# Moving the second clips of tiles 11 to 13 and the rests of the biases on VectorE, and the second units' passes on ScalarE

### What does this kernel compute?

```python
# 16 heads over 64 keys per batch; the weights of the attention are folded together ahead of the tiles
x = x + tanh(g_xattn) * attention(layernorm(x), ctx)      # scores, softmax, mix with values

def bit_linear(x, w, b):
    scale_x = 127.0 / clip(max(abs(x), axis=-1), 1e-05)
    x_dq = clip(round(x * scale_x), -128, 127) / scale_x
    gamma_w = clip(mean(abs(w)), 1e-05)
    w_dq = clip(round(w / gamma_w), -1, 1) * gamma_w      # ternary weights
    return x_dq @ w_dq.T + b

h = layernorm(x)
x = x + tanh(g_ffn) * bit_linear(silu(bit_linear(h, gate_w, gate_b)) * bit_linear(h, val_w, val_b), out_w, out_b)
```

### Which lines change?

The second clip of the units of tiles 11, 12 and 13 is taken from the end of its own step on VectorE to the middle of the next, between the two maxima and behind the statistics. The second rounding of the same units is taken on ScalarE from the end of its own step to the next, ahead of the exponential. The two `bias_rest` go from the ends of steps 11 and 12 to behind the low parts of the probabilities in steps 12 and 14. For tiles 4 to 10, 14 and 15 nothing moves.

```diff
 ScalarE, attend(t, s)
                 if t == 3:
                     sums(3, 1)
+                if NM * TB <= t <= NT - 2:
+                    tern(t - 1, 1)
                 if t == NT - 1:
                     x_integers(0, 0, 0)
                 act.wait_ge(a_sub, t + 1)
...
                 if TB <= t < NT - 1:
                     tern(t, 0)
-                    if t < NT - 2:
+                    if t < NM * TB - 1:
                         tern(t, 1)
 VectorE, attend(t, s), between the two maxima (half == 0)
                             dve.wait_ge(a_xn, NT)
                             for part in range(3):
                                 x_stats(0, 0, part)
+                        if NM * TB <= t <= NT - 2:
+                            clip(t - 1, 1)
...
                 if t:
                     prob_low(t - 1, 1 - s)
+                if t in (NM * TB, NT - 2):
+                    bias_rest(t // (NT - 2))
...
-                if TB <= t < NT - 2:
+                if TB <= t < NM * TB - 1:
                     clip(t, 1)
-                if t in (NM * TB - 1, NM * TB):
-                    bias_rest(t - NM * TB + 1)
```

### What does the profiler show before the change?

One profiled execution on the slowest core, in us unless ns is written; L12 is line 12 of the kernel. 1 busy time (PEld: TensorE's weight loads), 2 busy tenths in 40 slices (PEclk: granted clock), 3 DMA queues, 4 the chain that ended last, 5 costly groups with the idle time before them and its releaser, 6 DMA issues.

```text
span 474.3 us, 7117 instructions
## 1 busy us (share of the span) xinstructions
PE 461.9 (97%) x2342; PEld 227.3 (48%) x2342; DVE 391.8 (83%) x725; ACT 298.4 (63%) x426; POOL 125.0 (26%) x199
## 2 busy tenths in 40 slices
PE   7997999999999999999998999999999999999996
PEld 6775784444344445444543444344444444444442
DVE  2378777668968989999999988999998988888783
ACT  3665997775666888888876647454654445554440
POOL 0000000002222222222222221344444444443510
PEclk9999999999999999999999999999999999999999
DMA  8997000047699999999869945233434444333444
GB/s 256 336 391 326 1 0 1 18 160 265 164 283 229 246 315 266 247 246 270 188 147 202 217 128 78 59 64 63 109 82 92 90 91 91 81 80 82 103 68 111
DMA packets 124606, 74.06 MB, mean 156 GB/s; under 512 B 100384, under 2 KB 107040, under 8 KB 124064
## 3 DMA queue, kind: packets, MB, share of 16 engines
q1 hardware_dynamic: 123744, 73.36, 61.4%
q10 hardware_dynamic: 832, 0.33, 0.3%
HBM read 45.61 MB, written 4.19 MB: 105 GB/s over the span
## 4 chain that ended last, share of the span: by engine, by line
PE 70%; DVE 15%; ACT 6%; DMA 3%; SPq 3%; issue 2%; POOL 0%; ACTq 0%; DVEq 0%; POOLq 0%
PE B L1008 24%; PE B L1033 12%; PE B L917 7%; PE B L947 7%; PE B L890 6%; DVE RA L1198 5%; PE B L859 4%; ACT RA L615 2%; PE B L1000 2%; DVE RA L1190 2%; DVE ssum L1282 2%; SPq L333 2%; DMA RA<-L_ffn_gate_w 1%; PE B L844 1%; ACT RA L622 1%
## 5 line engine op out<-in xcount | busy, mean ns | idle before, releaser
L1008 PE MATMUL B<-GA,RA 128*128 128x512 bf16 x512 | 116.4, 380 | 0.0
L917 PE MATMUL B<-GA,RA 128*128 128x512 f16 x384 | 86.1, 379 | 1.7 <-DVE RA L1270 1.7
L947 PE MATMUL B<-VA,RA 128*128 128x512 f16 x384 | 85.5, 379 | 0.3 <-DMA RA<-RA 0.2
L1008 PEld LDWEIGHTS B<-GA,RA 128*128 128x128 bf16 x512 | 47.3, 98 | 60.2 <-issue 7.5
L731 ACT ACTIVATE GA<-B,unscale 128x512 f32<-128x512 f32 x64 | 43.1, 685 | 28.5 <-PE B L1008 27.1
L1033 PE MATMUL B<-VA 128*128 128x512 bf16 x256 | 59.8, 379 | 1.0 <-DVE XA L1389 1.0
L917 PEld LDWEIGHTS B<-GA,RA 128*128 128x128 f16 x384 | 37.1, 98 | 48.7 <-issue 5.6
L947 PEld LDWEIGHTS B<-VA,RA 128*128 128x128 f16 x384 | 37.1, 98 | 44.5 <-issue 1.6
L1341 DVE SCALAR_TENSOR_TENSOR VA<-B,unscale,GA 128x512 f32<-128x512 f32 x64 | 47.0, 747 | 13.0 <-PE B L1008 10.6
L446 POOL TENSOR_TENSOR RA<-RA,rsum 128x1024 f32<-128x1024 f32 x16 | 34.8, 2177 | 85.3 <-DVE rsum L1286 85.3
L1033 PEld LDWEIGHTS B<-VA 128*128 128x128 bf16 x256 | 24.9, 98 | 31.5 <-DVE XA L1389 1.5
(11 more groups left out here) (134 smaller groups left out, 669.0 us busy)
## 6 DMA issues: line engine op xcount, KB each, us to landing
RA<-L_ffn_gate_w SPq DMA_DIRECT2D x16, 512.0 KB, 4.5
RA<-L_ffn_out_w SPq DMA_DIRECT2D x16, 512.0 KB, 4.5
RA<-L_ffn_val_w SPq DMA_DIRECT2D x16, 512.0 KB, 5.1
VA<-L_xattn_Wq SPq DMA_DIRECT2D x4, 1024.0 KB, 12.1
XA<-L_xattn_Wo SPq DMA_DIRECT2D x4, 1024.0 KB, 13.5
XA<-x SPq DMA_DIRECT2D x4, 1024.0 KB, 7.9
out<-XA SPq DMA_DIRECT2D x16, 256.0 KB, 2.2
VA<-L_xattn_w_kc_q SPq DMA_DIRECT2D x4, 384.0 KB, 5.4
```

What stands on the lines that cost most here:

```text
L917: mm = pe.matmul(B01[:, half, :], xnT[:, s, xp, m, :], GA[:, gp, m, b, 512 * half:512 * half + 512], start=(n == 0), stop=(n == 3 * DM - 1))
L947: mm = pe.matmul(B45[s][:, :], probT[:, s, pp, j, :], VA[:, b, vp, j, :], start=(j == 0 and n == 0), stop=(j == NJ - 1 and n == 2))
L1008: mm = pe.matmul(bank, xqT[:, s, m, :], w[:, c // 2, 2 * (c % 2):2 * (c % 2) + 2, :, m, :], start=(first and m == 0), stop=(not first and ...
```

### How long did it take before?

| | |
|---|---|
| Time, median of 3 runs | 476.31 us |
| Profiled execution, time | 476.12 us |
| Profiled execution, span | 474.3 us |
| TensorE matmul busy | 461.9 us (97%) |
| VectorE busy | 391.8 us (83%) |
| ScalarE busy | 298.4 us (63%) |
| GpSimd busy | 125.0 us (26%) |
| Granted TensorE clock | 1.0 over the whole span |
| TensorE's wait for L1270 (all of it ahead of L917) | 1.7 us |

### What was predicted before the run?

Around tiles 12 to 15 TensorE was taken to bound the kernel with gaps, VectorE also close to the limit. Regaining 0.23 + 1.25 = 1.48 us was forecast; 476.3 - 1.45 gives 474.9 us, range 474.3 to 476.2.

### What happened to the run time?

The kernel needs nearly the same time, 0.38% less.

The kernel after takes 474.36 us, the median of 5 runs (473.47 to 475.37), against 476.31 us for the kernel before (475.00 to 477.08, 5 runs). The ratio is 0.9962, with a 95% interval of 0.9948 to 0.9977: faster by 1.95 us, or 0.4%.

What follows compares the result with a forecast made beforehand.

Steps and rivals of the forecast that it cites:

- The mechanism: VectorE, tiles 11 to 13: clips held up by GpSimd's multiplication shorten once moved, 0.8 to 1.6 us each, closing TensorE's waits.
- the part of the rests of the biases: VectorE: the rests, 1.27 us each, no longer stand ahead of the next subtraction of the maxima.
- the rival case: Clips stay 2.39 us anywhere; TensorE waits at tile 14's low part; 476.3 us, or 476.8; within 0.2% had chance 0.20.
- the idle time of two rows: TensorE's waits for the subtraction ahead of the scores of tiles 13 and 14: 0.23 + 1.25 = 1.48 us won back.
- VectorE's slack: VectorE gains 2.4 to 4.8 us in all, which should swallow unit reloads delayed some 1.5 us by ScalarE's later passes.

### Why was the prediction right?

The forecast was 474.9 us (474.3 to 476.2), by gaining back 1.48 us of TensorE's waits for VectorE (the sum took off 1.45); 474.36 us were measured, 1.95 us less than before. The mechanism was the one forecast. The size of the gain, the part of the rests of the biases and the place of the wait in the rival case were not.

**The main cause: the clips no longer meet GpSimd's multiplication.** The prediction read a clip of 2.39 us behind the reciprocal, against 0.80 us elsewhere, as held up by GpSimd's 2.27 us multiplication of the probabilities. That was right: the moved clips take 0.80 to 0.81 us. The proof is the run that moved nothing and only cut the multiplication in steps 11 to 13 from 2.27 to 0.77 us: the clips fell to 0.89 us in their old place, and the kernel took 474.00 us against 476.30 us. VectorE had no idle time ahead of the subtractions that held TensorE, so only shorter instructions of its own could bring them sooner. With three clips 1.6 us shorter each they come before TensorE needs them, and TensorE's wait for them falls from 1.7 to 0.3 us. The Trainium skill, "SBUF — State Buffer", section "SBUF: two separate sides", says that VectorE and GpSimd share one pair of ports as an exclusive lock, held for a whole instruction, and that VectorE takes part in it in its two-port modes and, against a GpSimd instruction that reads SBUF, with two inputs in SBUF. The traces agree: the clip takes 2.39 us in place of 0.80 and ends 0.54 us after the multiplication, and a rest of the biases (two inputs in SBUF) takes 2.93 us in place of 1.27 when it stands there, while the addition that now stands beside the multiplication, with one input in PSUM, keeps its 0.74 us. The clip has one tensor input in SBUF; that it runs in a two-port mode is not shown here.

**VectorE's time is what TensorE's gaps are made of.** The prediction said that with clips of 2.39 us wherever they stand TensorE would wait later for what it won, and the time would be 476.3 us. That a longer clip costs the gain held. With the whole change, each moved clip done three times (2.5 us) and the probability parts of tile 12 turned ahead on the DMA queue, the kernel took 476.56 us against 476.39 us. The wait lay in another place than forecast: 1.20 us for GpSimd's multiplication of step 14, ahead of the turning of tile 14, and not ahead of the mix behind it. The second rest of the biases, which now stands ahead of that step's reciprocal, holds the multiplication as late as before.

**The gain was forecast too small, 1.48 for 1.95 us.** The term taken for it was the idle time of two rows, 0.23 + 1.25 us. By starts of groups, 5.58 and 6.59 us against the 5.18 us of two that follow closely, the two gaps are 0.40 + 1.41 = 1.81 us. Smaller losses at the next three borders, 0.15, 0.19 and 0.23 us, went as well, and 0.34 us came back as a later start of the mix of tile 13, of which the profile shows 0.22 us as a wait for its turned parts; another 0.09 us came back between the first two mixes of the stretch. Over the whole stretch TensorE takes 56.97 us before and 55.03 us after. The prediction's sentence that no more could come from here, as TensorE is busy behind the gaps and the two mixes at 272.25 us run back to back, missed the 0.15 to 0.23 us: those 48 matmuls took 10.75 us before and 10.52 us after, and the 0.23 us between is a gap that the row hides.

**The part of the rests of the biases was seen wrongly.** The prediction counted them as 1.27 us that leave the path of the subtractions, beside the gain of the clips. The two do not add up like that. Moved alone, the rests gained nothing clear of noise (476.54 against 476.30 us), as VectorE's total stays and a wait of 1.16 us comes 17 us later. With the clips moved and the rests left, the rest stands beside the multiplication and takes 2.93 us, so VectorE's time per step is as before (3.73 against 3.66 us in step 12). That kernel took 478.71 us, and 476.65 us once a delay on the DMA queue was taken out: no gain either. In these runs both had to leave that place for either to gain.

**The later passes of ScalarE cost little here, but were near to costing more.** The prediction said that VectorE's slack would swallow them. For VectorE that held: its clips wait 1.8 us for reloads in all, 2.0 us before. Whether the passes have a part in the 0.34 us lost ahead of the mix of tile 13 stays open. The pass of that tile's second unit ends at 262.44 us, the turning of the unit and that of the probability parts follow it at once, and the latter takes the DMA queue 5.42 us, against 4.04 us before and 3.35 us with the multiplication cut short and nothing moved, where that mix starts without the delay.

In the kernel with only the clips and the passes moved, the pass of tile 12 ended at 255.3 us, and the DMA queue, which had the turning of that unit ahead of the turning of the probability parts, brought these 2.15 us too late for the mix of tile 12. With the parts put ahead in the queue, and nothing else, 478.71 us became 476.65 us. In the kernel after the pass ends at about 252.7 us and the mix of tile 12 does not wait. The clips are as short in both kernels; what differs up to there is that one rest of 1.28 us stands on VectorE's path in place of two of 2.93 us.

### What carries over to other kernels?

Compare the durations of one instruction at its different places: where one of VectorE's is three times as long beside a GpSimd instruction as elsewhere, put there something that this GpSimd instruction does not slow (here an addition that reads PSUM), and look at what moves up into the place, as it inherits the hold-up. Count the time won on a pacing engine over the whole stretch up to where it is needed last, and not at the first gap that closes. Measure gaps on TensorE between starts of equal groups, and before making an instruction later, read the in-order queue behind it for transfers that have nothing to do with it.

### What did the hardware show beside this?

GpSimd is held up as well, when the clip of VectorE has begun first. Its power instruction on a single column takes 0.55 us in the kernel before and 0.98 us beside a clip of 0.81 us in the kernel after:

```profile
241.83 0.55 POOL L431 TENSOR_TENSOR rs<-ve,mhalf 128x1 f32<-128x1 f32 x1 [0.78 <-DVE ve L1164]
```

```profile
239.66 0.98 POOL L431 TENSOR_TENSOR rs<-ve,mhalf 128x1 f32<-128x1 f32 x1 [0.78 <-DVE ve L1166]
```

With three clips in a row there it takes 1.46 us.

The granted clock of TensorE fell behind a gap in some executions. With the clips done three times TensorE was idle for 2.13 us, and the 24 matmuls behind the gap took 7.03 us in place of 5.34; the stretch from 260 to 270 us shows a mean clock of 0.83 (columns: stretch, its length, busy us and instructions of each engine, clock, DMA share, GB/s).

```profile
260.00:270.00 10.00, 8.01 (x30) 3.31 (x31) 9.74 (x16) 6.13 (x6) 1.92 (x3) 0.83 0.81 191
```

Of 12 executions of this kernel 6 had a mean clock of 0.996 and took 478.4 to 479.3 us, and 6 had 1.0 and took 476.6 to 477.5 us: the fall costs about 1.8 us. A mean of 0.83 over these 10 us means that about a third of them ran at the lower of the two levels (1.2 in place of 2.4 GHz). With the same clips and the parts turned ahead, where the trace has no gap over 1.2 us in the stretch, all 11 executions had a mean clock of 0.999 or 1.0. Of the 12 executions with the rests moved alone one had 0.993 and took 481.7 us, so it is not tied to the 2 us gap alone. The gap does not bring the fall each time either: with only the clips and the passes moved, the profiled execution has a wait of 2.15 us and a clock of 1.0 behind it, and 2 of 6 executions had 0.996. Part of what the long waits cost is this clock.

The Trainium skill, "TensorE: Matmul & The Clock Gate", section "Part 1: The HAM clock gate", says that the clock is set by how busy TensorE has been recently. The trace agrees in that the fall came behind the longest gap, and the runs show that the same kernel meets it in some executions only.
